# Expert tiles of a routed feed-forward: one more pipeline stage, and the ten transposes of a tile in one block

**Profile.** The page is one execution under the profiler, slowest core; times in us unless marked ns, Lnnn a source line. Parts: engine busy times, 40 slices in busy tenths (PEclk is TensorE's granted clock), DMA queues, the critical chain, the costliest instruction groups (busy, mean ns, idle before and its releaser), DMA issues.

```text
span 517.2 us, 10362 instructions
## 1 busy us (share of the span) xinstructions
PE 453.1 (88%) x2641; PEld 393.2 (76%) x2642; DVE 224.2 (43%) x530; ACT 192.2 (37%) x372; POOL 246.7 (48%) x316
## 2 busy tenths in 40 slices
PE   2979888878444999999999999999999999999991
PEld 2758877766343778888888888888888888888881
DVE  2225555555591344344444443443443443443440
ACT  1043333332051444445545432453553354323320
POOL 0022554441252286386886842477476267522221
PEclk9965878786558999999999999999999999999997
DMA  6611322111620024234424330024135001010010
GB/s 183 248 66 41 107 99 83 42 42 41 203 83 18 13 103 128 94 101 141 160 101 165 138 110 22 25 105 182 33 112 186 27 14 41 20 31 23 22 29 19
DMA packets 25691, 44.00 MB, mean 85 GB/s; under 512 B 4217, under 2 KB 21421, under 8 KB 23631
## 3 DMA queue, kind: packets, MB, share of 16 engines
q1 hardware_dynamic: 22223, 34.76, 19.9%
q0 software_dynamic: 3456, 9.09, 5.4%
HBM read 35.42 MB, written 8.81 MB: 86 GB/s over the span
## 4 chain that ended last, share of the span: by engine, by line
PE 80%; DVE 6%; issue 5%; DMA 3%; ACT 2%; SPq 1%; POOL 1%; POOLq 0%; ACTq 0%; DVEq 0%
PE pa L1059 18%; PE pg L1059 18%; PE py L1077 18%; PE ph L1069 5%; PE ps_s L976 3%; PE ps_o L986 3%; PE ps_x L966 2%; PE ps_q L948 2%; PE px L1046 2%; DMA x_sorted<-residual_rows,idx_now 2%; PE ps_s L1032 2%; DVE masked L666 1%; DVE x_row L687 1%; PE ps_l L995 1%; DMA router_b_all<-in_L_ffn_router_b 1%
## 5 line engine op out<-in xcount | busy, mean ns | idle before, releaser
L444 POOL TENSOR_TENSOR w_lo<-staging,w_hi x84 | 106.8, 1301 | 5.0 <-ACT w_hi L600 4.0
L851 DVE TENSOR_TENSOR ht_lo<-ph,ht_hi 128x512 fp32r<-128x512 f32 x70 | 48.5, 692 | 134.6 <-ACT ht_hi L579 134.6
L579 ACT CAST ht_hi<-ph 128x512 fp32r<-128x512 f32 x70 | 41.1, 587 | 120.9 <-PE ph L1069 85.9
L1077 PE MATMUL py<-w_hi,ht_hi 128*128 x280 | 81.1, 290 | 0.9 <-DVE out_tile L859 0.9
L1077 PE MATMUL py<-w_hi,ht_lo 128*128 x280 | 78.2, 279 | 0.0
L1077 PE MATMUL py<-w_lo,ht_hi 128*128 x280 | 78.1, 279 | 0.0
L1059 PE MATMUL pa<-w_hi,xt_hi 128*128 (+1 forms) x140 | 58.8, 420 | 1.7 <-DVE xt_lo L839 1.7
L1059 PE MATMUL pa<-w_hi,xt_lo 128*128 (+1 forms) x140 | 55.6, 397 | 0.0
L1059 PE MATMUL pg<-w_hi,xt_hi 128*128 (+1 forms) x140 | 55.6, 397 | 0.0
L1059 PE MATMUL pa<-w_lo,xt_hi 128*128 (+1 forms) x140 | 55.6, 397 | 0.0
L1059 PE MATMUL pg<-w_hi,xt_lo 128*128 (+1 forms) x140 | 55.6, 397 | 0.0
(11 more groups left out here) (167 smaller groups left out, 700.9 us busy)
## 6 DMA issues: line engine op xcount, KB each, us to landing
staging<-in_L_ffn_w SPq DMA_DIRECT2D x24, 1024.0 KB, 4.9
residual_rows<-x_row SPq DMA_DIRECT2D x8, 516.0 KB, 4.2
x_in<-in_x SPq DMA_DIRECT2D x8, 512.0 KB, 4.4
x_sorted<-residual_rows,idx_now POOLq DMA_INDIRECT x37, 3.7
out<-out_tile,idx_now POOLq DMA_INDIRECT x35, 2.5
w_in<-in_L_xattn_W SPq DMA_DIRECT2D x2, 256.0 KB
ctx_in<-in_ctx SPq DMA_DIRECT2D x1, 308.0 KB
mask_in<-in_fside_1xSxS SPq DMA_DIRECT2D x1, 308.0 KB, 5.0
```

What stands on the lines that cost most here:

```text
L444: lo = nc.gpsimd.tensor_tensor(out=w_lo[:, bass.ds(dst + q * QW, QW)], in0=staging[:, bass.ds(src + q * QW, QW)], in1=w_hi[:, bass.ds(dst ...
L579: nc.scalar.copy(ht_hi[:, j], ph[j][:]).then_inc(hhi_ready[j], 1)
L851: nc.vector.tensor_tensor(out=ht_lo[:, j], in0=ph[j][:], in1=ht_hi[:, j].bitcast(FP32), op=ALU.subtract).then_inc(hlo_ready[j], 1)
L1077: last = mm(py[:, 0:D], ht[:, j, c * P:(c + 1) * P], w[:, bass.ds(slot + (DC * PW + (j * HC + c) * D), D)], start=j == 0 and n == 0, stop= ...
```

**Timings so far.**

| what | before |
|---|---|
| time, median of 3 runs | 521.36 us (516.38 to 521.38) |
| the profiled execution | 519.15 us, its span 517.2 us |
| PE busy | 453.1 us, 88% of the span |
| POOL busy | 246.7 us, 48% |
| DVE busy | 224.2 us, 43% |
| ACT busy | 192.2 us, 37% |
| PE's share of the chain that ended last | 80% |
| PE busy from 195 to 500 us | 100% in every stretch, at a granted clock of 1.00 |

**Task.**

```python
# x: 4096 tokens x 256 after the attention layer, h = layernorm(x)
logits = h @ router_w + router_b
route = softmax(logits, axis=1)
max_prob, max_ind = max(route), argmax(route)
for e in range(8):
    a, g = split(h @ w1[e])          # 256 -> 2 x 1024
    y = silu(a) * g @ w2[e]          # 1024 -> 256
    out = where(max_ind == e, y, out)
x = x + tanh(g_ffn) * out * max_prob
```

**Patch.**

- PE's order in one round becomes: up of tile t (both halves), row transposes of t+1, hidden transposes of both halves of t-1, down of t-2. Before the loop there are two tiles of up, after it there are two tiles of down.
- On ACT, `h_high` works on tile t-1 in round t. `x_high(t+1)` stands behind the activation of half 1, and the cast of a weight piece no longer waits for the last down product of the expert before.
- On DVE, the order is `norm(t+1)`, `x_low(t+1)`, both `multiply(t)`, `h_low(t-1, 0)`, `finish(t-2)`, `h_low(t-1, 1)`; before it was `multiply(t, 0)`, `norm`, `x_low`, `multiply(t, 1)`, `h_low(t, 0)`, `finish(t-1)`, `h_low(t, 1)`.
- POOL scatters tile t-3 in round t, where it was t-1; the ring of residuals grows from 4 to 8.
- `up(t, j)` also waits until `hidden` half j of tile t-1 is made, as this reads the same PSUM tiles.

```diff
@@ -46,7 +46,7 @@
     HALF = 512
     HC = HALF // P
     HOT = 8
-    RES = 4
+    RES = 8
     XR = 4
     assert DC == 2 and F == 2 * HALF and (F // P) * D == PW and D * F2 == DC * P * PW
 
@@ -448,18 +448,21 @@
                     lo.then_inc(w_ready, 1)
 
 
-            for t in range(3):
+            for t in range(5):
                 if t:
                     pool.wait_ge(xnorm_ready, t)
                     pool.wait_ge(res_ready, t)
                 gather(t, t)
-            low_part(0)
-            with pool.Fori(1, total) as t:
+                if t >= 2:
+                    low_part(t - 2)
+            with pool.Fori(3, total) as t:
                 pool.wait_ge(xnorm_ready, t + 2)
                 pool.wait_ge(res_ready, t + 2)
-                gather(t + 2, t * 2 + 1)
-                scatter(t - 1, t * 2 + 2)
+                gather(t + 2, t * 2 - 1)
+                scatter(t - 3, t * 2)
                 low_part(t)
+            scatter(total - 3, total * 2 - 1)
+            scatter(total - 2, total * 2)
             scatter(last_tile, total * 2 + 1)
             pool.wait_ge(gathered, total * 16 + 32)
             pool.wait_ge(scattered, total * 16)
@@ -581,28 +584,30 @@
             residual_copy(0)
             x_high(0)
 
-            def tile(t, start):
-                gate_half(t, 0, start)
+            def tile(t):
+                gate_half(t, 0, isinstance(t, int) and t == 0)
                 residual_copy(t + 1)
-                act.wait_ge(up_psum[1], t + 1)
+                gate_half(t, 1, isinstance(t, int) and t == 0)
                 x_high(t + 1)
-                gate_half(t, 1, start)
                 piece = act.value_load(tile_piece[:, bass.ds(t, 1)], min_val=0, max_val=E * PIECES - 1)
-                first = act.value_load(tile_first[:, bass.ds(t, 1)], min_val=0, max_val=MAXT)
-                h_high(t, 0, start)
+                if not (isinstance(t, int) and t == 0):
+                    h_high(t - 1, 0, isinstance(t, int) and t == 1)
                 with act.If(piece > 0):
 
                     slot = ((piece // PIECES) & 1) * EW
                     src = (piece % PIECES) * PW
-                    act.wait_ge(down_psum[1], first + 1)
                     act.wait_ge(piece_loaded, (piece + 1) * 16)
                     act.wait_ge(piece_loaded, (piece + 1) * 16)
                     nc.scalar.copy(w_hi[:, bass.ds(slot + src, PW)], staging[:, bass.ds(src, PW)]).then_inc(w_hi_ready, 1)
-                h_high(t, 1, start)
-
-            tile(0, True)
-            with act.Fori(1, total) as t:
-                tile(t, False)
+                if not (isinstance(t, int) and t == 0):
+                    h_high(t - 1, 1, isinstance(t, int) and t == 1)
+
+            tile(0)
+            tile(1)
+            with act.Fori(2, total) as t:
+                tile(t)
+            h_high(last_tile, 0, False)
+            h_high(last_tile, 1, False)
 
 
         @block.vector
@@ -860,23 +865,30 @@
                                                in1=residual[:, bass.ds((t & (RES - 1)) * D, D)], op0=ALU.mult,
                                                op1=ALU.add).then_inc(out_ready, 1)
 
-            def tile(t, start):
-                multiply(t, 0, start)
+            def tile(t):
+                start = isinstance(t, int) and t == 0
                 norm(t + 1)
                 x_low(t + 1)
+                multiply(t, 0, start)
                 multiply(t, 1, start)
-                h_low(t, 0)
                 if not start:
-                    finish(t - 1)
-                h_low(t, 1)
+                    h_low(t - 1, 0)
+                if not (isinstance(t, int) and t < 2):
+                    finish(t - 2)
+                if not start:
+                    h_low(t - 1, 1)
 
             dve.sem_inc(out_ready, 1)
             norm(0)
             x_low(0)
-            tile(0, True)
-            tile(1, False)
-            with dve.Fori(2, total) as t:
-                tile(t, False)
+            tile(0)
+            tile(1)
+            tile(2)
+            with dve.Fori(3, total) as t:
+                tile(t)
+            h_low(last_tile, 0)
+            finish(dve.snap((last_tile - 1) & (P - 1)))
+            h_low(last_tile, 1)
             finish(last_tile)
 
 
@@ -1051,6 +1063,8 @@
 
                 if j == 0:
                     pe.wait_ge(xlo_ready, t + 1)
+                if not (isinstance(t, int) and t == 0):
+                    pe.wait_ge(hidden_ready[j], t)
                 n = 0
                 for k in range(DC):
                     for xt, ws in ((xt_hi, (w_hi, w_lo)), (xt_lo, (w_hi,))):
@@ -1063,8 +1077,8 @@
 
             def transpose_h(t, j, start=False):
                 pe.wait_ge(hidden_ready[j], t + 1)
-                if j == 0 and not start:
-                    pe.wait_ge(hlo_ready[0], t)
+                if not start:
+                    pe.wait_ge(hlo_ready[j], t)
                 for c in range(HC):
                     last = nc.tensor.transpose(ph[j][:, c * P:(c + 1) * P], hidden[:, j, c * P:(c + 1) * P], ident[:])
                 last.then_inc(ht_psum[j], 1)
@@ -1086,31 +1100,44 @@
             up(0, 0, 0)
             up(0, 1, 0)
             transpose_x(1)
+            up(1, 0, 0)
+            up(1, 1, 0)
+            transpose_x(2)
             transpose_h(0, 0, start=True)
+            transpose_h(0, 1, start=True)
 
             expert_now = pe.alloc_register("expert_now")
             expert_old = pe.alloc_register("expert_old")
+            expert_older = pe.alloc_register("expert_older")
             pe.reg_mov(expert_now, 0)
             pe.reg_mov(expert_old, 0)
-            with pe.Fori(1, total) as t:
+            pe.reg_mov(expert_older, 0)
+            with pe.Fori(2, total) as t:
                 now = pe.snap(expert_now)
                 old = pe.snap(expert_old)
+                older = pe.snap(expert_older)
                 pe.wait_ge(w_ready, now * PIECES + DC)
                 up(t, 0, (now & 1) * EW)
-                transpose_h(t - 1, 1)
                 up(t, 1, (now & 1) * EW)
                 following = pe.value_load(tile_expert[:, bass.ds(t + 1, 1)], min_val=0, max_val=E - 1)
                 transpose_x(t + 1)
-                transpose_h(t, 0)
-                pe.wait_ge(out_ready, t)
-                pe.wait_ge(w_ready, old * PIECES + PIECES)
-                down(t - 1, 0, (old & 1) * EW)
-                pe.wait_ge(hlo_ready[1], t)
-                down(t - 1, 1, (old & 1) * EW)
+                transpose_h(t - 1, 0)
+                transpose_h(t - 1, 1)
+                pe.wait_ge(out_ready, t - 1)
+                pe.wait_ge(w_ready, older * PIECES + PIECES)
+                down(t - 2, 0, (older & 1) * EW)
+                down(t - 2, 1, (older & 1) * EW)
+                pe.reg_mov(expert_older, old)
                 pe.reg_mov(expert_old, now)
                 pe.reg_mov(expert_now, following)
             old = pe.snap(expert_old)
+            older = pe.snap(expert_older)
+            transpose_h(last_tile, 0)
             transpose_h(last_tile, 1)
+            pe.wait_ge(out_ready, last_tile)
+            pe.wait_ge(w_ready, older * PIECES + PIECES)
+            down(last_tile - 1, 0, (older & 1) * EW)
+            down(last_tile - 1, 1, (older & 1) * EW)
             pe.wait_ge(hlo_ready[0], last_tile + 1)
             pe.wait_ge(out_ready, last_tile + 1)
             pe.wait_ge(w_ready, old * PIECES + PIECES)
```

**After the run.** Slower: a run takes 0.85% more time than it did.

| | before | after |
|---|---|---|
| time, median of 6 runs each | 518.71 us (516.38 to 521.38) | 524.38 us (522.19 to 526.14) |
| ratio, 95% interval | | 1.0085 (1.0044 to 1.0127) |
| profiled execution, and its span | 519.15 us, 517.2 us | 524.55 us, 522.5 us |
| PE busy | 453.1 us, 88% | 455.5 us, 87% |
| DVE busy | 224.2 us, 43% | 220.0 us, 42% |

The change made the kernel slower by 0.85%, where a small gain was forecast. (The two medians stand 1.1% apart, inside the interval.) No engine has new work worth the name. The row transposes of each tile (`px`) are a mark in both traces, and they cut the expert stage into three stretches. The start runs from the row transposes of tile 0 to those of tile 3, the loop from there to the last ones (tile 35, one beyond the last real tile), the tail from there to the end of the span.

A forecast was written before the change was run, and what follows sets the result against it. TensorE was taken to bound the expert stage, busy throughout at clock 1.00, one tile every 9.5 us. Terms -2.7 - 2.0 + 1.7 = -3.0 us, with some more possible, gave 517.8 us, range 513 to 523 us.

The forecast's parts named there:

- two savings and one cost: Expert stage: 2.7 us saved on returns from transposes, 2.0 us on waits for the norm, 1.7 us added in the tail.
- an earlier first gather: Before the loop: some further gain possible beyond the -3.0 us sum, given no separate size.
- The start I leave even.: First tiles of the expert stage: the change neither gains nor loses time there.
- A return from transposes to matmuls costs 0.08 us, 2.7 us in all.: TensorE, each tile: one of two returns vanishes, the one into the up product; 0.08 us over 34 tiles, 2.7 us saved.
- The norm first in the round ends a wait of 2 us in all.: Row transposes wait for normalised rows on 20 tiles; norm first on VectorE removes this, 0.1 us a tile, 2 us.
- the way to the other side: VectorE and GpSimd run late in tiles loading weights: 0.4 us in 21 tiles, 527 us; slower by over 1%: 0.10.
- 1.7 us more in the tail.: After the last up product: two down products share one PSUM tile and output buffer, finishes 4.6 us apart; 1.7 us added.
- The added wait for the hidden values ends about 1 us before it matters.: Deeper pipeline: the added wait for hidden values should end about 1 us before it matters, so no cost.

**Why the prediction was wrong.**

The forecast was 517.8 us: two savings and one cost, -3.0 us in sum, taken from 521.36 us, the median of three runs, which leaves some 0.6 us for an earlier first gather. Measured were 524.38 us against 518.71, the medians of six each; the first row transposes came no earlier (164.86 against 164.76 us). The main cause is the start of the loop, which the forecast put at nothing: it lost 3.0 of the 5.2 us by which the expert stage got longer.

- **"The start I leave even."** This step failed, and it is the main cause. The change puts two up products ahead of the first down product. In the loop, the split of the rows and the multiply that the next up product now waits for run under the hidden transposes and a down product; in the first two rounds there is no down product. TensorE was idle for 1.88 us there and then for 1.21 us, where the kernel before had idled 0.73 us at the first place, and after the first gap its granted clock fell from 1.00 to 0.50, so that the next up product took 7.2 instead of 5.6 us. About half of the 3.0 us is the clock, the rest the gaps. With ScalarE and VectorE reordered in the first two tiles and the gather of tile 3 moved forward, the start took 24.2 instead of 26.7 us. The Trainium skill, in "TensorE: Matmul & The Clock Gate", Part 1, puts it as "the default state is throttled, and activity releases the throttle"; the two levels in this trace agree, though one of four profiles with the same gap kept the full clock.
- **A return from transposes to matmuls costs 0.08 us, 2.7 us in all.** This step failed in full. The second matmul after a block does start 0.08 us late, but that is the unpaid part of the transposes ahead of it. Blocks of four, six and ten all come to 0.11 us a transpose, and a quiet tile takes 9.49 us with two returns or with one. With the hidden transposes of one half put back between the up halves alone, it stayed at 9.49 us. The Trainium skill's section "Back-to-back issue gap" of the same page gives about 81 ns for a sustained stream of weight load and matmul at 128 columns. These float32 transposes show 110 ns, and the measurement decides; that section's reason, that both operations set the spacing of a stream, is compatible with a price per transpose.
- **The norm first in the round ends a wait of 2 us in all.** This failed. The waits fell from 19 to 8 between 195 and 500 us, but the loop grew by 0.6 us. First in the round is not early: on VectorE the norm stands behind the finish of the round before, which waits for a scatter that GpSimd issues behind a 5.1 us weight part and a gather. Nor is the place in the round all there is to the wait: the norm takes 0.41 us alone, but 0.75 to 0.88 us beside the weight part before the change and up to 1.53 us after it. In the tiles that load weights it ended up to 0.28 us too late, and tiles took 9.8 and 9.55 us in turn where they had taken 9.6. With the scatter issued before the gather alone, 7 of the 8 waits went and the loop took 304.5 instead of 306.6 us; with the hidden transposes of one half put back between the up halves alone, which makes the row transposes due 0.44 us later, all went and it took 303.6. The size of the term was about right: the loop loses 2.9 us in all against 32 tiles of 9.49 us, and lost 2.3 us before. The forecast had named work that runs late in tiles that load weights as the way to the other side, at 0.4 us in 21 tiles; it was 0.3 us in 8 tiles.
- **1.7 us more in the tail.** The size came out, 1.6 us, in part by luck. The forecast set one round of finish, scatter and landing, 4.6 us, against a down product of 2.8 us, and left out the eight transposes that moved with it, 0.9 us; with them the last round of 4.5 us costs 0.8 us. With buffers of its own for the last tile alone, the tail fell by 1.0 us. The remaining 0.6 us are not settled: TensorE still waits about 0.9 us there for a low part that stands behind the first finish, and no run took that wait away. Three down products, not two, follow the last up product.
- **The added wait for the hidden values ends about 1 us before it matters.** Right in the loop, where no up product waited for them; wrong in the first two rounds, where it ended both gaps.

So the two savings of 4.7 us came to a loss of 0.6, the cost in the tail came in the size forecast, and 3.0 us at the start were not in the sum. With the start, the last tile and the order of the transposes all mended, the deeper pipeline is as fast as the kernel before (ratio 0.9987, 0.9950 to 1.0024). In the profile its loop is then 2.2 us shorter than before, at 9.49 us a tile, where TensorE is busy without a break; the two ends take back 0.9 us of that, and the times do not resolve the rest.

**What to carry to other kernels.**

A deeper software pipeline must be costed in three parts, the steady round, the fill and the drain. Write down for the first rounds which work covers each dependency chain, since the work that hides it in the loop may not exist there yet. Do not read an overhead from one odd distance between two starts: take the whole block, less one usual distance, for two block sizes, and see whether it grows with the count or with the number of blocks. When an instruction is moved to the front of a round on an in-order engine, look at the wait that now stands right ahead of it at the end of the round before.

**What the runs showed of the hardware.**

- A float32 transpose of 128x128 costs 0.11 us of TensorE in a block at a granted clock of 1.00, wherever the block stands, although the first matmul behind a block of four starts only 0.36 us after it; the rest shows in the distance to the second matmul.
- A gap of 2.26 us from the row transposes to the next matmul (1.88 us idle) was followed by the half clock in three profiles of four, one of 1.36 us (0.97 us idle) in none of three. In those three profiles the next up product took 7.2 us; in the fourth it took 5.7.
- VectorE's norm of 128x256 values took 0.41 us alone, 0.75 to 0.88 us in the kernel before and up to 1.53 us in the changed one while GpSimd made a low part of weights (2.06 us once at the start), though VectorE's `hidden` and `ht_lo` operations kept their 0.68 to 0.69 us. The Trainium skill, "GPSIMD Engine Reference", Specifications, lists GpSimd's SBUF interfaces as shared with VectorE, with contention for VectorE instructions in a two-port mode or with two SBUF inputs. The slowing of the norm, which reads SBUF alone, agrees with the sharing; which of the two conditions it meets no run shows.
